# The shared expert's last groups as a loop, and three groups before the routed experts

## The diff under test

- `FRONT` goes from 2 to 3: group 2 runs before the routed units. Parts of group 1's up product move in between the last steps of the second sweep.
- Groups 3 to 7 become a loop on TensorE (`pe.Fori`), with waits against a register; the wait for the last unit's result now stands between the up and the down product. ScalarE and VectorE keep straight-line code.
- The turned tile that the sweep makes for the router (`x3t`) is kept for all 16 tiles in `turned3`, by one more ScalarE copy for each tile; the groups read it, and their transposes on TensorE go. `XN3` becomes a ring of four tiles, whose places are reused once scattered.
- ScalarE's second sweep, partly a loop before, is now written out.
- Each clearing DMA clears one block of 128 rows of all eight experts, and the first scatter waits for the first eight of them, the ninth tile's for the rest.
- In self-attention the queries' split comes one or two operations sooner on ScalarE and VectorE, and the first third of their load is issued before the keys' store.

```diff
@@ -134,7 +134,8 @@
     GROUPS = NT // GT
-    FRONT = 2
+    FRONT = 3
+    RING = 4
     BURST = 4
@@ -202,7 +203,7 @@
     reg = Region(nc, r3, top)
-    XN3 = reg.place("XN3", [P, NT, D], F32)
+    turned3 = reg.place("turned3", [P, NT, DC, P], F32)
     xt2h = reg.place("xt2h", [P, DC, P], F32R)
@@ -244,6 +245,7 @@
     hth = reg.place("hth", [P, KF, GN], F32R)
+    XN3 = reg.place("XN3", [P, RING, D], F32)
     reg = Region(nc, r3p, top)
@@ -377,14 +379,15 @@
-        def queries_in(t):
+        def queries_in(t, parts=(0, 1, 2)):
             p, u = t // 2, t % 2
...
                 sp.wait_ge(a["S"], C + 4 * (t - 1))
-            for c, part in enumerate((0, 0, 1)):
+            for c in parts:
+                part = (0, 0, 1)[c]
                 for e in range(2):
@@ -414,30 +417,32 @@
             queries_out(p)
+            queries_in(2 * p, (0,))
             keys_out(p)
-            queries_in(2 * p)
+            queries_in(2 * p, (1, 2))
             keys_in(2 * p)
...
-        slot_tiles = slots.rearrange("(t p) d -> t p d", p=P)
-        def clear(t, n):
-            sp.dma_start(slot_tiles[bass.ds(t, n)].rearrange("t p d -> p t d"),
-                         zeros[:, :].unsqueeze(1).broadcast_to([P, n, D])).then_inc(zeroed, 16)
+        block_rows = slots[0:E * TOK, :].rearrange("(e t p) d -> t p e d", e=E, p=P)
+        spare_rows = slots[E * TOK:SLOTS * P, :].rearrange("(t p) d -> p t d", p=P)
+        SPARE = SLOTS - NT * E
...
         sp.dma_start(shared_b2[:, :], sb2.rearrange("(o n) -> o n", o=1).broadcast_to([P, D])).then_inc(ld["biases"], 16)
-        with sp.Fori(0, NT) as t:
-            clear(t * E, E)
-        clear(NT * E, SLOTS - NT * E)
+        for n, done in enumerate(zeroed):
+            with sp.Fori(NT // 2 * n, NT // 2 * (n + 1)) as t:
+                sp.dma_start(block_rows[bass.ds(t, 1)].rearrange("t p e d -> p (t e) d"),
+                             zeros[:, :].unsqueeze(1).broadcast_to([P, E, D])).then_inc(done, 16)
+        sp.dma_start(spare_rows, zeros[:, :].unsqueeze(1).broadcast_to([P, SPARE, D])).then_inc(zeroed[-1], 16)
         sp.wait_ge(c["o"], C + NT)
...
-        sp.wait_ge(scattered, 16 * 2 * NT)
+        for r in range(RING):
+            sp.wait_ge(scattered[r], 16 * 2 * NT // RING)
         sp.wait_ge(rt_done, 1)
@@ -662,11 +667,11 @@
                 pool.wait_ge(c["x3c"], C + t + 1)
-                if t == 0:
-                    pool.wait_ge(zeroed, 16 * (NT + 1))
+                if t in (0, NT // 2):
+                    pool.wait_ge(zeroed[t * 2 // NT], 8 * NT + 16 * (t * 2 // NT))
                 for k in range(2):
                     pool.indirect_dma_start(slots, bass.IndirectOffsetOnAxis(dest[:, t, k:k + 1], 0),
-                                            XN3[:, t, :], None).then_inc(scattered, 16)
+                                            XN3[:, t % RING, :], None).then_inc(scattered[t % RING], 16)
@@ -725,14 +730,10 @@
     tile_banks = (PQ[2][:, 0, 0:D], PQ[3][:, 0, 0:D])
-    group_x = PQ[2][:, 1, :]
...
         return pair_banks if g else (*pair_banks[:3], PQ[3][:, 0, :])
-    def turned_bank(g):
-        return group_x if g else PQ[1][:, 0, :]
@@ -1081,23 +1082,10 @@
-        def group_transposes(g):
-            if g == 0:
-                pe.wait_ge(c["exp"], C + 3 * NT)
-            if g == 1:
-                pe.wait_ge(c["pl"], C + 3 * NT)
-            pe.wait_ge(c["x3c"], C + GT * (g + 1))
-            pe.wait_ge(h["xl"], g)
-            for m in range(GT):
-                for ch in range(DC):
-                    last = pe.transpose(turned_bank(g)[:, ch * GN + m * P:ch * GN + (m + 1) * P],
-                                        XN3[:, GT * g + m, ch * P:(ch + 1) * P], ident[:, :])
-            last.then_inc(h["xT"], 1)
-        def group_up(g, pairs=range(4)):
+        def group_up(g, pairs=range(4), banks=None):
             pe.wait_ge(h["xl"], g + 1)
             for pair in pairs:
-                bank = up_banks(g)[pair]
+                bank = (banks or up_banks(g))[pair]
                 for k in range(2):
@@ -1109,11 +1097,11 @@
         def group_down(g, tiles=range(GT)):
-            if g:
-                pe.wait_ge(h["y"], GT * (g - 1) + tiles[-1] + 1)
+            if type(g) is not int or g:
+                pe.wait_ge(h["y"], g * GT - GT + tiles[-1] + 1)
             for k in range(KF):
                 if tiles[0] == 0 and k % 2 == 0:
-                    pe.wait_ge(h["hl"], 4 * g + k // 2 + 1)
+                    pe.wait_ge(h["hl"], g * 4 + k // 2 + 1)
                 for m in tiles:
@@ -1124,16 +1112,21 @@
             pe.wait_ge(c["wl"], C + NT)
+            pe.wait_ge(c["exp"], C + 3 * NT)
             group_up(0, (0, 1))
...
             group_up(0, (2, 3))
-            group_transposes(1)
             group_down(0, (0,))
+            group_down(0, (1,))
+        def third_up():
+            group_up(1, (0,))
         pe.wait_ge(ld["small"], 48)
-        sweep(pe, 0, NT // 2, cross, 7, behind=(lambda: None, lambda: group_transposes(0), first_up, second_up), begin=EARLY)
+        sweep(pe, 0, NT // 2, cross, 7, behind=(lambda: None, lambda: None, first_up, second_up, third_up), begin=EARLY)
+        group_up(1, (1,))
         pe.wait_ge(rt, RT_COUNTED)
@@ -1171,19 +1164,19 @@
-        group_down(0, (1,))
-        for g in range(1, FRONT):
+        group_up(1, (2, 3))
+        pe.wait_ge(ld_b1, 16)
+        pe.wait_ge(rt, 6 * NT + 1)
+        pe.transpose(b1_ps, b1_rows[:, :], ident[0:E * KF, 0:E * KF]).then_inc(b1_turned, 1)
+        group_down(1)
+        for g in range(2, FRONT):
             group_up(g)
-            if g == 1:
-                pe.wait_ge(ld_b1, 16)
-                pe.wait_ge(rt, 6 * NT + 1)
-                pe.transpose(b1_ps, b1_rows[:, :], ident[0:E * KF, 0:E * KF]).then_inc(b1_turned, 1)
-            group_transposes(g + 1)
-            group_down(g)
+            if g < FRONT - 1:
+                group_down(g)
+        group_down(FRONT - 1, (0,))
         pe.wait_ge(rt_done, 1)
-        pe.wait_ge(h["y"], GT * FRONT)
         unit_transposes(0)
+        group_down(FRONT - 1, (1,))
         begin = 0
@@ -1193,14 +1186,14 @@
                 pe.wait_ge(w2_split, e + 1)
+                if e == 0:
+                    pe.wait_ge(h["y"], GT * FRONT)
                 unit_down(e, i)
...
-        pe.wait_ge(f["y"], C + begin * 2)
-        for g in range(FRONT, GROUPS):
-            group_up(g)
-            if g + 1 < GROUPS:
-                group_transposes(g + 1)
+        with pe.Fori(FRONT, GROUPS) as g:
+            group_up(g, banks=pair_banks)
+            pe.wait_ge(f["y"], C + begin * 2)
             group_down(g)
@@ -1321,10 +1314,10 @@
                 first_exponentials(0)
+            if odd and p < NT // 2:
+                queries_high(p)
             if is_tile(t - 1):
                 evicted(4 * t - 1)
-            if odd and p < NT // 2:
-                queries_high(p)
             if is_tile(t):
@@ -1364,7 +1357,9 @@
                 act.wait_ge(c["xn3"], C + i - 5)
-                copy(XN3[:, bass.ds(i - 6, 1), :].rearrange("p t d -> p (t d)"), XN3c[:, :]).then_inc(c["x3c"], 1)
+                if i - 6 >= RING:
+                    act.wait_ge(scattered[(i - 6) % RING], 32 * ((i - 6) // RING))
+                copy(XN3[:, (i - 6) % RING, :], XN3c[:, :]).then_inc(c["x3c"], 1)
             if on[2]:
@@ -1379,7 +1374,7 @@
                     copy(xt2h[:, :, :], cross_x.rearrange("p (c n) -> p c n", c=DC)).then_inc(c["xh"], 1)
-            if type(i) is int and i == EARLY:
+            if i == EARLY:
                 act.wait_ge(a["x1"], C + NT)
@@ -1394,10 +1389,15 @@
                     last.then_inc(c["ph"], 1)
+            if on[5]:
+                act.wait_ge(c["x3"], C + i - 4)
+                copy(turned3[:, i - 5, :, :], x3t[:, :, :]).then_inc(c["x3k"], 1)
         def group(g):
-            act.wait_ge(h["xT"], g + 1)
-            copy(gxh[:, :, :].rearrange("p c n -> p (c n)"), turned_bank(g)).then_inc(h["xh"], 1)
+            act.wait_ge(c["x3k"], C + GT * (g + 1))
+            if g:
+                act.wait_ge(h["up"], 4 * g)
+            copy(gxh[:, :, :].rearrange("p c (m n) -> p m c n", m=GT), turned3[:, GT * g:GT * (g + 1), :, :]).then_inc(h["xh"], 1)
@@ -1433,7 +1433,11 @@
-        sweep(act, 0, NT // 2, cross, 7, behind=(lambda: None, lambda: group(0), first_gelu, second_gelu), begin=EARLY)
+        behind = {NT + 1: lambda: group(0), NT + 2: first_gelu, NT + 3: second_gelu}
+        for i in range(EARLY, NT + 7):
+            cross(i, i % 2, [0 <= i - n < NT for n in range(7)])
+            if i in behind:
+                behind[i]()
         for g in range(1, FRONT):
@@ -1671,12 +1675,12 @@
                 inverse_sums(4 * t)
+            if odd and p < NT // 2:
+                queries_low_part(p)
             if is_tile(t - 2) and t - 2 < NT - 1:
...
                 peaks(4 * t + 2)
-            if odd and p < NT // 2:
```

(27 more changed lines are left out.)

## The computation

```python
x = x + attn(layernorm(x))           # 16 heads of 16, each token sees a window of 64 keys
x = x + cross_attn(layernorm(x), ctx)  # 16 heads, 77 context rows of 192
x = x + ffn(layernorm(x))
...
def ffn(xf):                         # 2048 tokens
    h_shared = gelu(xf @ shared_w1 + shared_b1) @ shared_w2 + shared_b2   # 256 -> 1024 -> 256
    routing = softmax(xf @ router_w + router_b)                            # 8 experts
    sel_w, sel_idx = top_k(routing, 2)
    sel_w = sel_w / (sum(sel_w) + 1e-9)
    residual = sum over e of combine[:, e] * (gelu(xf @ exp_w1[e] + exp_b1[e]) @ exp_w2[e] + exp_b2[e])
    return h_shared + residual
```

## Where the time went without the edit

| what | value |
|---|---|
| time, median of 3 (lowest to highest) | 729.21 us (723.95 to 734.49) |
| the profiled execution's own time | 724.85 us |
| its span, mean granted clock | 723.1 us, 0.986 |
| TensorE matmul busy | 679.2 us, 94% |
| TensorE weight load busy | 639.5 us, 88% |
| VectorE busy | 412.1 us, 57% |
| ScalarE busy | 432.9 us, 60% |
| GpSimd busy | 390.5 us, 54% |
| chain of waits: TensorE, VectorE, issue, the sync queue's L427 | 67%, 11%, 6%, 5% |
| hardware DMA queue q1, software queue q0 | 60.86 MB, 26.09 MB |

### One profiled run, no edit

How to read it: one execution, slowest core, us unless ns; L and a number is a source line. 1 busy time by engine, 2 the same in 40 slices (tenths; PEclk the granted TensorE clock), 3 DMA queues, 4 the chain that set the end, 5 groups by cost and what they waited for, 6 DMA issues and landing times.

```text
span 723.1 us, 17449 instructions
## 1 busy us (share of the span) xinstructions
PE 679.2 (94%) x5652; PEld 639.5 (88%) x5652; DVE 412.1 (57%) x1033; ACT 432.9 (60%) x1621; POOL 390.5 (54%) x394
## 2 busy tenths in 40 slices
PE   8998999999989959999897899999999999998897
PEld 8896888888669859999897899999999999997887
DVE  4776777777757757999955334233333423334544
ACT  3537888888878756777843655445463544543442
POOL 7215666666757537777746948996392000034520
PEclk9999999999999988999999999999999999999999
DMA  9457555555309960000411453555151111123420
GB/s 264 138 148 226 139 142 134 137 138 133 96 2 368 384 230 29 29 24 27 147 46 63 137 173 110 175 196 190 44 176 58 44 44 44 44 68 93 118 72 30
DMA packets 95187, 87.86 MB, mean 122 GB/s; under 512 B 31899, under 2 KB 86901, under 8 KB 95125
## 3 DMA queue, kind: packets, MB, share of 16 engines
q1 hardware_dynamic: 85749, 60.86, 28.1%
q0 software_dynamic: 7776, 26.09, 11.3%
q10 hardware_dynamic: 1600, 0.15, 0.2%
HBM read 49.84 MB, written 37.22 MB: 120 GB/s over the span
## 4 chain that ended last, share of the span: by engine, by line
PE 67%; DVE 11%; issue 6%; SPq 5%; ACT 3%; POOL 1%; DMA 1%; another core or an unknown queue 1%; DVEq 0%; POOLq 0%; ACTq 0%
PE PQ L278 15%; PE PQ L280 14%; PE PQ L279 14%; PE PQ L905 5%; SPq L427 5%; PE PQ L921 3%; PE PQ L847 3%; PE PQ L893 2%; PE PQ L827 2%; PE PQ L1106 2%; PE PQ L1108 2%; PE PQ L1107 2%; PE PQ L1157 1%; PE PQ L885 1%; DMA slots<-zeros 1%
## 5 line engine op out<-in xcount | busy, mean ns | idle before, releaser
L1491 DVE TENSOR_TENSOR htl<-PQ,hth 128x512 fp32r<-128x512 f32 x112 | 74.6, 688 | 134.8 <-ACT hth L1210 124.9
L278 PE MATMUL PQ<-wts,hth 128*128 128x256 f32 x448 | 128.8, 288 | 3.3 <-issue 2.2
L1452 ACT ACTIVATE PQ<-PQ,b_all 128x256 f32<-128x256 f32 x160 | 64.9, 444 | 107.8 <-PE PQ L280 106.5
L280 PE MATMUL PQ<-wts,htl 128*128 128x256 f32 x448 | 126.1, 281 | 1.5 <-issue 1.5
L279 PE MATMUL PQ<-wts,hth 128*128 128x256 f32 x448 | 125.2, 280 | 1.6 <-issue 1.6
L565 POOL TENSOR_TENSOR prob<-prob,rden 128x512 f32<-128x512 f32 x64 | 67.1, 1048 | 47.5 <-DVE rden L1622 45.7
L1375 ACT ACTIVATE prob<-PQ,negm 128x77 f32<-128x77 f32 x240 | 74.5, 365 | 30.2 <-DVE negm L1787 29.9
L1289 ACT ACTIVATE prob<-PQ,negm 128x128 f32<-128x128 f32 x256 | 90.6, 384 | 2.2 <-issue 2.0
L278 PE MATMUL PQ<-fxh,wts 128*128 128x256 f32 x320 | 88.6, 277 | 1.6 <-DVE fxl L1491 1.6
L278 PEld LDWEIGHTS PQ<-wts,hth 128*128 128x128 f32 x448 | 85.0, 190 | 5.0 <-issue 4.5
L280 PE MATMUL PQ<-fxh,wts 128*128 128x256 f32 x320 | 88.5, 277 | 0.0
(11 more groups left out here) (241 smaller groups left out, 2005.2 us busy)
## 6 DMA issues: line engine op xcount, KB each, us to landing
slots<-zeros SPq DMA_DIRECT2D x16, 1024.0 KB, 10.2
raw<-in_L_ffn_exp_w_dram POOLq DMA_DIRECT2D x16, 1024.0 KB, 6.1
Q<-turned_q SPq DMA_DIRECT2D x96, 64.0 KB, 2.3
K<-turned_k SPq DMA_DIRECT2D x48, 128.0 KB, 2.5
xf_sb<-slots SPq DMA_DIRECT2D x22, 256.0 KB, 2.8
slots<-y_sb SPq DMA_DIRECT2D x20, 256.0 KB, 2.2
turned_q<-flat_q SPq DMA_DIRECT2D x32, 128.0 KB, 2.4
turned_k<-flat_k SPq DMA_DIRECT2D x8, 512.0 KB, 3.3
```

What stands on the lines that cost most here:

```text
L278: pe.matmul(o, lh, rh, start=start, stop=False)
L280: return pe.matmul(o, ll, rh, start=False, stop=stop)
L1452: nc.scalar.activation(half, half, ACT.Gelu, bias=b1_all[:, at:at + 1]).then_inc(f["act"], 1)
L1491: return dve.tensor_tensor(o, whole, high.bitcast(F32), ALU.subtract)
```

## Timing with the edit

New time over old: 0.9813, so faster.

The changed kernel took 713.34 us (median of 10, 708.28 to 715.62) against 727.86 us (median of 10, 722.51 to 734.99). The ratio is 0.9813 with a 95% interval of 0.9777 to 0.9848, so about 13.6 us less.

The account below looks back on a forecast made before the run. TensorE, 94% busy, was taken to bound the kernel and all three places changed, apart from one DMA wait. 10.5 + 12.5 - 3 + 2.5 + 0.4 was given as about 22.5 us, from 729.2 to about 707 us, range 698 to 717.

Parts of the forecast that it names:

- shorter wait for the cleared slots: Before GpSimd's first scatter: waiting for half the clearing DMAs, already landed by then, removes the stall; 10.5 us.
- the five last groups: Tail behind the units: a TensorE loop without transposes speeds up the groups, 12.5 us, less 3 us for gathered tiles.
- the third group in front: Group 2 before the units costs about as much as behind; group 1's up products fill 2.5 us, dropped transposes save 0.4.
- I read the difference as the cost of straight-line code on TensorE: Tail: groups 14.4 us apart should take about 11.2 us as a loop without transposes; four steps give 12.5 us.
- a collision with the gathers: First tail group: VectorE waits for gathered tiles and a faster TensorE runs into that; 3 us back.
- The extra copy and the written-out sweep on ScalarE: Second sweep: they stay inside ScalarE's idle time; in the slower case, some 1.5 us on each of 16 steps.
- The sooner queries: Self-attention: the earlier split and load of the queries were counted as nothing.

## Review

### Why the prediction was right in its range and wrong in its sum

The measured 713.3 us lies in the range of 698 to 717 us and the direction was right, but the likeliest case, 707 us, was 6 us too fast. Gains in us, as predicted and as the traces have them:

| term | predicted | traces |
|---|---|---|
| shorter wait for the cleared slots | 10.5 | 7.9 |
| the five last groups (71.0 us; before 80.7 for six, less one of 11.4) | 12.5 - 3 = 9.5 | -1.7 |
| the third group in front (11.4 less 4.9) | 2.5 + 0.4 = 2.9 | 6.5 |
| the units | 0 | 0.6 |

That the time still fell in the range is in part luck: the third term made up for a part of the second.

**The main cause of the gain** is the shorter wait for the cleared slots. With that part alone on the kernel before, the time was 0.987 of before (0.980 to 0.994), about 9 of the 13.6 us (5 to 14 by the interval). With the long wait put back into the changed kernel, the first routed unit came 7.7 to 8.9 us later and the timed run about 4 us later, within overlapping intervals. The prediction gave 10.5 us for it. The mechanism was right and the term too big: GpSimd's last normalization moved by 7.9 us. The prediction took the step of 22.3 us across the wait as lost beyond a step of 11.5 us. Without the wait that step was 12.5 us, and the two steps behind it, 18.5 us before, were 19.7, as the other engines had run ahead during the wait. The rest of the difference went in small delays up to the last tile.

**The step that failed** is "I read the difference as the cost of straight-line code on TensorE". The difference was that between 14.4 us for a group of the tail and 11.2 us expected of a loop, and the step was worth 12.5 us less 3. Written out again in the changed kernel, TensorE's tail was no slower (0.9756 against 0.9813 and 0.9801). The difference between a group of 14.4 us and one of 11.5 us comes from the gathers of routed rows. During a burst of them ScalarE and VectorE pause with nothing in the profile to wait for, TensorE stands behind them or by itself, and one gap of 2.3 us on TensorE was followed by 3.2 us at a granted clock of 0.53. Without the gathers every group took 11.5 us and the kernel 699.9 us (0.9591); with plain DMAs of the same bytes it took 698.7 us (0.9619). So 13 to 16 us lie there, as much as the whole change brought, and the change left them as they were. A loop on ScalarE as well did not remove the pauses (0.9809).

The prediction named a collision with the gathers, as VectorE's wait for gathered tiles, and priced it at 3 us once. That wait is not in the traces: none of the 32 additions of gathered rows has idle time before it. What is there is a pause of several engines in each of three groups. The trace of the kernel before held the clue: its gathers end at 693.3 us, and its last two groups, from 696.3 us on, took 11.7 and 11.4 us in the same straight-line code. A mean over four groups, 57.6 us, hid that. Some slips in the working are small: four steps at 3.2 us are 12.8 and not 12.5, 22.3 less 11.5 is 10.8 and not 10.5, and the terms as written add up to 22.9 and not 22.5.

The Trainium skill, page "DMA: Bandwidth & Descriptors", section "SWDGE vs HWDGE vs iDMA", states that DMAs issued from GpSimd, plain and indirect, both have their descriptors made in software there. No trace here shows who makes them; by that rule software descriptors alone would not be the cause, since the plain DMAs ran without a pause.

**The third group in front** was taken to cost what it cost behind, less 2.9 us. The stretch from the last normalization to the first unit grew by 4.9 us, while the tail lost a step of 11.4 us, so this term was too small by 3.6 us. The gain is not the group's own: with two groups in front the kernel was as fast or faster (0.9744). It belongs to the rest of the change. With that and two groups in front, the first unit comes 5.2 us sooner (394.48 us) than in the kernel before with the clearing part alone (399.73 us). The up products of group 1 between the last steps of the sweep and the transposes that went are the likely causes; neither was tried by itself.

The sum as the traces have it: 7.9 for the clearing, 4.9 back in front of the units, 0.6 in the units, 9.7 in the tail, 13.3 us. The extra copy and the written-out sweep on ScalarE cost nothing that shows: GpSimd's normalizations follow each other every 9.5 us as before. The sooner queries moved nothing that shows: the first normalization of the second sweep came at 214.33 and 214.72 us in two traces of the changed kernel and at 214.76 before.

### What to carry to other kernels

Before a slow stretch is put down to the form of the code, compare it with the same code where a neighbour is silent: here the last two groups, without gathers, already ran as fast as the loop. A wait that a whole pipeline stands behind can be worth less than its length (here 7.9 of 10.1 us), since the other engines run ahead in it. A DMA wait that covers more than its first user needs is cheap to split. A burst of indirect gathers beside dense matmuls can cost more than their transfer; try whether plain DMAs of the same bytes do it too before the schedule around them is rebuilt.

### What the runs showed of the hardware

- In bursts of eight indirect gathers (1.25 us apart, 128 KB each) ScalarE, VectorE and TensorE paused: TensorE for up to 2.4 us at a time, VectorE for up to 4.6 us beyond its usual wait, ScalarE for 1.6 to 3 us and once for 5.2, with straight-line code and with loops on TensorE and ScalarE. Plain DMAs of the same size from the same queue caused none. What in the gather does it stays open, and so does whether the scatters of the second sweep do the same; that was not tried.
- The loop over the units had two paces, 11.50 us for a unit in eight of the ten profiled executions and 11.65 us in two (the clearing part alone, and two groups in front), constant from the second or third unit on, at full granted clock in both. The stretch 540 to 620 us of the changed kernel and then of the clearing part alone:

```profile
540.00:620.00 80.00, 80.00 (x698) 80.00 (x697) 27.80 (x49) 40.45 (x91) 4.00 (x1) 1.00 0.14 45
```

```profile
540.00:620.00 80.00, 80.00 (x690) 80.00 (x689) 28.37 (x49) 40.39 (x91) 1.38 (x1) 1.00 0.15 46
```

That is 3 us over twenty units, a fifth of what the change brought, and the granted clock does not show it. Both executions with the slower pace are of kernels with two groups in front of the units, but the kernel before has two there as well and ran at 11.50 us. The cause of the second pace was not looked for.
